# Scores given one step in advance in the attention of a small transformer layer

## The edit

TensorE's step s computed the scores of step s first. Now it computes those of step s + 1 there, the last step of a head those of the first step of the next head, and the scores of the very first step are computed ahead of the loop. So when a step with `sum_values` begins it, the scores of the next step are already computed. The other engines' programs, the buffers and all counts that are waited for are the same.

```diff
--- before.py
+++ after.py
@@ -1238,8 +1238,10 @@
 
             def step(at):
                 for h, s in at:
-                    if s < UH:
-                        score(h, s)
+                    if s + 1 < UH:
+                        score(h, s + 1)
+                    elif s + 1 == UH and not last_head(h):
+                        score(h + 1, 0)
                 for h, s in at:
                     if key_unit(h, s):
                         hk, v = key_unit(h, s)
@@ -1259,6 +1261,7 @@
                     if (s - OUT + 1) % 4 == 0 and 0 <= q < UH // 4:
                         sum_values(h, q)
 
+            score(0, 0)
             heads(pe, step, unrolled=True)
```

## What the kernel has to compute

```python
def _L0_attn_ref(x, Wq, bq, Wk, bk, Wv, bv, rel_table, Wpk, bpk, Wpq, bpq, Wo, bo):
    ...
    q = shape_heads(x @ Wq + bq)
    k = shape_heads(x @ Wk + bk)
    v = shape_heads(x @ Wv + bv)
    pos = jnp.arange(Sx)
    ids = jnp.clip(pos[:, None] - pos[None, :], -(MAX_LEN - 1), MAX_LEN - 1) + (MAX_LEN - 1)
    pos_k = (rel_table @ Wpk + bpk)[ids].reshape(Sx, Sx, H, D)
    pos_q = (rel_table @ Wpq + bpq)[ids].reshape(Sx, Sx, H, D)
    scores = jnp.einsum('bhid,bhjd->bhij', q, k)
    scores = scores + jnp.einsum('bhid,ijhd->bhij', q, pos_k)
    scores = scores + jnp.einsum('ijhd,bhjd->bhij', pos_q, k)
    scores = scores / math.sqrt(D * 3.0)
    attn = jax.nn.softmax(scores, axis=-1)
    out = jnp.einsum('bhij,bhjd->bhid', attn, v)
    out = out.transpose(0, 2, 1, 3).reshape(Bx, Sx, EMB)
    return out @ Wo + bo
...
h = _L0_tok_ref(x, ...)                      # 16 x 512 tokens, 192 wide
h = h + _L0_attn_ref(_layernorm(h), ...)     # 12 heads of 16
h = h + _L0_ffn_ref(_layernorm(h), ...)
return h
```

## The kernel as it stood

| | |
|---|---|
| median of 3 runs | 1795.24 us (1792.58 to 1814.68) |
| profiled execution, its time | 1808.79 us |
| its span | 1807.2 us |
| busy: PE, PEld, DVE, ACT, POOL | 1434.2, 1102.2, 1192.9, 920.6, 986.5 us |
| mean granted TensorE clock | 0.906 |
| DMA | 374.88 MB, mean 207 GB/s; busy tenths 8 or 9 through the attention |
| PE idle before scores (L1197) | 12.1 us, 9.4 of them until gB had landed |
| transfers in the attention, median issue to landing | ubD<-UK 5.9 to 6.2 us, XQ<-ubD 5.1 to 6.4 us |

### Profiler output for the unedited kernel

One profiled execution on the slowest core, in us unless ns is written; L12 is line 12 of the kernel. 1 busy time (PEld: TensorE's weight loads), 2 busy tenths in 40 slices (PEclk: granted clock), 3 DMA queues, 4 the chain that ended last, 5 costly groups with the idle time before them and its releaser, 6 DMA issues. The chain is left out here.

```text
span 1807.2 us, 51947 instructions
## 1 busy us (share of the span) xinstructions
PE 1434.2 (79%) x17336; PEld 1102.2 (61%) x17336; DVE 1192.9 (66%) x3140; ACT 920.6 (51%) x1750; POOL 986.5 (55%) x1092
## 2 busy tenths in 40 slices
PE   4010034449999999999999999999999989597996
PEld 2000013127887878777878887787878777474666
DVE  0079996446777777777777777677777767355543
ACT  0000026426777767777777767676777734223330
POOL 7604623205767666767767676666676767601220
PEclk9999985558999999999999999999999999755777
DMA  2110006998989898999999998989898941120006
GB/s 48 13 24 0 1 6 167 299 371 279 319 284 334 266 327 273 320 283 332 284 317 293 302 306 283 299 283 323 273 341 272 312 138 41 38 57 8 1 0 183
DMA packets 269451, 374.88 MB, mean 207 GB/s; under 512 B 28316, under 2 KB 213668, under 8 KB 264542
## 3 DMA queue, kind: packets, MB, share of 16 engines
q1 hardware_dynamic: 267234, 371.19, 64.0%
q0 software_dynamic: 2048, 1.18, 0.5%
HBM read 175.00 MB, written 197.22 MB: 206 GB/s over the span
## 5 line engine op out<-in xcount | busy, mean ns | idle before, releaser
L1017 POOL TENSOR_TENSOR X<-X,mx 128x512 f32<-128x512 f32 x768 | 795.1, 1042 | 421.2 <-DVE mx L1146 420.8
L1078 ACT ACTIVATE UK<-UP 128x512 f32<-128x512 f32 (+1 forms) x688 | 375.4, 546 | 298.7 <-PE UP L1169 296.8
L1084 ACT ACTIVATE PT<-TU 128x512 f32<-128x512 f32 x768 | 457.9, 596 | 65.1 <-PE TU L1206 62.0
L1206 PE MATMUL TU<-ident,X 128*128 128x128 f32 x3072 | 467.9, 274 | 2.8 <-POOL X L1017 1.6
L1206 PEld LDWEIGHTS TU<-ident,X 128*128 128x128 f32 x3072 | 380.4, 141 | 48.2 <-POOL X L1017 9.2
L1108 DVE TENSOR_TENSOR XQ<-BI,XQ 128x512 f32<-128x512 f32 x480 | 331.8, 691 | 77.1 <-PE BI L1181 42.5
L1146 DVE CUSTOM_DVE_ANT_1 X<-SC,XQ 128x512 f32<-128x512 f32 x384 | 262.6, 685 | 132.4 <-PE SC L1197 122.1
L1146 DVE CUSTOM_DVE_ANT_0 X<-SC,XQ 128x512 f32<-128x512 f32 x384 | 260.6, 684 | 102.2 <-PE SC L1197 98.8
L1181 PE MATMUL BI<-FX,TT 96*128 96x64 bf16 (+1 forms) x4608 | 302.1, 220 | 24.8 <-DVE XQ L1108 21.4
L1197 PE MATMUL SC<-FX,gB 96*128 96x256 bf16 (+2 forms) x1536 | 304.5, 279 | 12.1 <-DMA gB<-gD_scratch 9.4
L1181 PEld LDWEIGHTS BI<-FX,TT 96*128 96x128 bf16 x4608 | 239.4, 107 | 90.2 <-DVE XQ L1108 67.6
(11 more groups left out here) (227 smaller groups left out, 1157.4 us busy)
## 6 DMA issues: line engine op xcount, KB each, us to landing
ubD_scratch<-UK SPq DMA_DIRECT2D x192, 512.0 KB, 6.2
ubD_scratch<-UK SPq DMA_DIRECT2D x192, 384.0 KB, 5.9
XQ<-ubD_scratch SPq DMA_DIRECT2D x192, 384.0 KB, 6.4
XQ<-ubD_scratch SPq DMA_DIRECT2D x192, 256.0 KB, 5.1
gB<-gD_scratch SPq DMA_DIRECT2D x96, 192.0 KB
gB<-gD_scratch SPq DMA_DIRECT2D x96, 128.0 KB
gD_scratch<-gparts SPq DMA_DIRECT2D x48, 192.0 KB, 2.9
gB<-gD_scratch SPq DMA_DIRECT2D x96, 64.0 KB
```

Source lines behind the costliest of these rows:

```text
L1017: pool.tensor_tensor(X[:, s % XR, :], X[:, s % XR, :], mx[:, s % XR:s % XR + 1].to_broadcast([P, S]), ALU.subtract).then_inc(s_sh, 1)
L1078: act.activation(UK[:, v // UG % UR, v % UG, cols], UP[:, cols], ACT.Copy).then_inc(s_uc, 1)
L1084: act.activation(PT[:, u % PR, :], TU[:, u % TB_, :], ACT.Exp, scale=SCALE).then_inc(s_ex, 1)
L1206: mm = pe.transpose(TU[:, u % TB_, jb * P:(jb + 1) * P], X[:, u % XR, jb * P:(jb + 1) * P], ident[:])
```

## Forecast, written ahead of the run

The prediction took the loop through the single bank BI, 1.41 us a chunk step, as the pace. It summed 1795 + 2 (bank) + 10 + 5 (gB waits) = 1812 us, less some given back: 1808 us, between 1788 and 1830.

## Timing with the edit

New time over old: 1.0114, so slower.

| | before | with the change |
|---|---|---|
| median of 10 runs | 1811.65 us | 1826.32 us |
| ratio, 95% interval | | 1.0114 [1.0066, 1.0162] |
| span of the profiled execution | 1807.2 us | 1832.0 us |
| PE idle before scores, of it until gB landed | 12.1, 9.4 us | 40.3, 25.0 us |

The change makes the kernel slower by 1.1 per cent, some 20 us. The ratio leaves out one slow run of the kernel before, of 2668.87 us; the two medians alone lie 0.8 per cent apart. Applied to the 1795.24 us of the first three runs the ratio gives 1816 us.

A forecast was written before the change was run, and what follows sets the result against it.

The forecast's parts named there:

- the earlier sums gain nothing: Attention steps with sums with P: most of VectorE's 115.7 us wait in 600 us goes, off the path; no gain counted.
- The rival by which VectorE's lead would ease the gates before the chunks: Some 480 chunk steps: running ahead removes gates of 0.07 us, 34 us, ending at 1765 us; no separate chance given.
- The wait for gB: First score of each quarter head: asked for 1.41 us sooner, load issue unmoved; old waits grow 10 us, new ones add 5 us.
- ten new ones: gB loads in the attention: about ten further loads wait 0.5 us each, 5 us.
- The bank that is not free: Head's end: the score into bank 1 waits for the last step's sum, about 0.2 us, 11 times, 2 us.
- What would be given back: Whole kernel: VectorE and ScalarE give back some of the added time, so 1808 us is forecast for a sum of 1812.

## Review

### Why the prediction was right in its direction and short in its size

**The main cause.** The change asks for five scores of each head's 64 before what they need is sure to be there. Four are the first scores with a newly loaded gB (the left operand of the scores, loaded anew for each quarter of a head), whose load is issued when it was; the fifth, of step 37, needs a bank that VectorE frees late, behind the inversion of the softmax sums. Given in advance alone, these five made the kernel's time 1.0136 [1.0092, 1.0180] of that before; with them put back and the other 59 in advance it was 1.0032 [0.9988, 1.0076]. The whole change is 1.0114 [1.0066, 1.0162]. In its trace TensorE waited 25.0 us for gB in place of 9.4 us, and nine stalls of 1.42 us or so at step 37 are new.

**That the earlier sums gain nothing: right.** The prediction held that VectorE's wait for scores lies off the path, because the next bias addition waits for the single bank BI, which TensorE reaches after the same matmuls. On the two pages, VectorE's idle time before the bias additions rose from 77.1 us to 267.5 us while that before its sums fell from 234.6 us (132.4 + 102.2) to 74.0 us (51.2 + 22.8). Heads without a wait for gB or for a bank took 94.73 to 95.05 us before, and 95.15 to 95.42 us with the scores in advance, gB loaded early and step 37 put back. The rival by which VectorE's lead would ease the gates before the chunks, ending at 1765 us (its own terms, 1795 less 34, give 1761), is refuted by these heads: none became shorter.

**The wait for gB: right in kind, and in sum with luck.** The prediction added 10 us for the waits that were there and 5 us for ten new ones, so 24.4 us in all; the page has 25.0 us. That close a hit is luck: the waits went from 10 to 31 in number, twice the new ones that were assumed, and the two other kernels that ask for the first scores a step sooner with the loads unmoved waited 29.2 us (step 37 put back) and 14.1 us (only the five in advance). With the loads issued two steps earlier, all scores still in advance, the waits fell to 1.6 us and the kernel to 0.9968 [0.9937, 1.0000] of the one before.

**The bank that is not free: the step that failed.** The prediction saw that a score given a step sooner needs its bank a step sooner, and looked for the consequence at the end of a head only, with 0.2 us, 11 times, 2 us. There the trace shows only short waits of a weight load, 0.2 us or so. It overlooked step 37. Once a head, between its sums of steps 33 and 34, VectorE inverts the softmax sums of the head before (1054.76 to 1057.71 us in one head after the change), and the score of step 37 needs the bank that the sum of step 34 frees. Before, TensorE had the sums with P of step 36 to do ahead of that score; now the score stands ahead of them, and the slack of the three banks, reduced by a step, no longer covers the inversion. TensorE stood for 1.42 us in eight heads and for 1.45 us in a ninth. Heads with this stall and no wait for gB took 96.24 us, heads with step 37 put back 95.15 to 95.42 us, so a stall costs 0.95 us in the mean: some 9 us for the nine, where the prediction had 2 us for the banks.

**What would be given back: not shown for the waits for gB.** From a sum of 1812 us the prediction took 4 us off for what VectorE and ScalarE would make up. Of the waits for gB nothing was made up: five heads of the change that have the stall and no spell at the lower clock took 97.65, 99.35, 98.97, 98.36 and 99.62 us, and less their waits for gB 96.34 to 96.46 us, against 96.24 us with the stall alone. Of each stall of 1.42 us some 0.5 us was made up, and its price of 0.95 us has that in it. The sum without the discount and with 9 us in place of 2 us for the banks is 1819 us, against 1816 us by the ratio.

**The inversion became longer, too.** Its cast took 0.67 or 0.97 us in eleven of twelve heads before and 1.56 to 1.62 us in ten after, and 0.195 us at its shortest in either kernel. It ends 0.05 us behind a GpSimd operation: in one head before at 1039.27 us, where one subtraction ended at 1039.22 us, in one after at 1056.96 us, where the second of two operations ended at 1056.91 us. VectorE, a sum ahead, now reaches the cast just behind the start of GpSimd's copy of the table (1055.30 us) and waits for that and the subtraction. The Trainium skill, "SBUF — State Buffer", section "Who interferes with whom", says that a cast of VectorE in a two-port mode takes a port pair shared with GpSimd, and that whichever issues first keeps it for its whole instruction. The trace agrees with the blocking, but the cast waited for the subtraction as well, which began half a microsecond behind it.

One trace tells this lengthening and the lost step apart. With only the five scores in advance VectorE is not a sum ahead. In one head its cast took 0.67 us, as before, and in the next 1.18 us:

```profile
759.02 0.67 DVE L1127 CAST over_parts<-over 128x64 bf16<-128x64 f32 x1
...
761.17 0.39 PE L1197 MATMUL SC<-FX,gB 96*128 96x384 bf16 x2 [0.90 <-DVE mx L1146]
```

```profile
855.70 1.18 DVE L1127 CAST over_parts<-over 128x64 bf16<-128x64 f32 x1
...
858.36 0.39 PE L1197 MATMUL SC<-FX,gB 96*128 96x384 bf16 x2 [1.41 <-DVE mx L1146]
```

With the cast as short as before TensorE still stood for 0.90 us, and 0.51 us more of cast made 0.51 us more of stall. So the lost step of slack is the larger part, and the longer cast adds to it.

**What stays open.** Putting back step 37 alone, with the loads late, gave no gain: 1.0174 [1.0126, 1.0223]. The stall was gone there (TensorE's waits for VectorE's maxima fell from 13.0 to 0.9 us), but in the traced execution the waits for gB rose to 29.2 us and nine spells of TensorE at its lower clock followed, against four. Whether the removed stall makes the loads later against their use, or this was the scatter of the DMA landings, was not tried. Nor were the early loads in the kernel before, so how much of the 0.9968 is their own gain, and what the scores in advance cost beside it, is not known from run times.

### What to carry to other kernels

An operation moved ahead shortens the allowance of everything that it waits for: list its waits (a load, a bank) for every step of the loop, the once-a-head steps above all, and move their producers with it. Idle time of an engine is worth nothing when its next operation waits for another bank anyway; see what ends the wait after the one that is removed. Where a change loses on a few steps only, give these few alone and all but these few: two runs then bound the cause from both sides.

### What the runs showed that was not expected

TensorE fell from 2.4 to 1.2 GHz (granted 1.0 to 0.5) for a few microseconds behind several of its waits. In the kernel with the change a wait of 1.24 us for gB ended at 953.24 us:

```profile
952.00:954.00 2.00, 0.76 (x6) 0.63 (x7) 1.29 (x3) 0.23 (x2) 1.60 (x2) 1.00 1.05 396
954.00:956.00 2.00, 2.00 (x26) 1.70 (x24) 0.79 (x2) 1.43 (x3) 0.45 (x1) 0.62 1.06 403
956.00:958.00 2.00, 2.00 (x34) 1.38 (x32) 1.97 (x6) 0.65 (x2) 1.32 (x2) 0.53 1.04 383
958.00:960.00 2.00, 2.00 (x24) 1.54 (x16) 1.90 (x4) 1.34 (x3) 1.27 (x2) 1.00 0.71 267
```

In such a spell a group of sums with P took 1.82 us in place of 1.08 us. It followed waits of 1.24, 1.76, 2.00 and 2.54 us in this execution, but not one of 2.07 us at 1150.22 or of 1.37 us at 1249.19, nor any stall of 1.42 us at step 37. The Trainium skill, "TensorE: Matmul & The Clock Gate", section "HAM oscillation — how this bites in real kernels", says that TensorE waiting for a DMA can be throttled to half rate, so that the work behind the wait starts cold; the spells agree with that. A wait for a load can thus cost more than its own length: in the kernel before, the head from 1133.96 to 1235.27 us had waits for gB of 2.91 us and two spells, and took 3.4 us more than an undisturbed 95.03 us and these waits together.

A scatter as large as the loss itself lies outside the attention. The unchanged program behind it took 244.6 us in the traced execution of the kernel before and 223.8 us in that with the early loads, 21 us less. TensorE's clock differs there, first the kernel before, then the one with the early loads:

```profile
1640.00:1680.00 40.00, 35.41 (x123) 18.90 (x123) 18.51 (x61) 11.56 (x27) 7.71 (x8) 0.54 0.00 0
```

```profile
1640.00:1680.00 40.00, 37.96 (x226) 21.23 (x224) 26.77 (x92) 18.69 (x47) 13.02 (x13) 0.93 0.01 1
```

In the same 40 us, which begin 77 us behind the last inversion in the one and 83 us in the other, TensorE did 123 against 226 matmuls. What decides the clock there was not looked for. A change in one stage is best priced from that stage's stretch of the traces as well, and not from a few run times alone.
